# A vision tower with routed experts: down products turned round, and four waits moved

**Profiler page.** One profiled execution on the slowest core, in us unless ns is written; L12 is line 12 of the kernel. 1 busy time (PEld: TensorE's weight loads), 2 busy tenths in 40 slices (PEclk: granted clock), 3 DMA queues, 4 the chain that ended last, 5 costly groups with the idle time before them and its releaser, 6 DMA issues.

```text
span 370.8 us, 6371 instructions
## 1 busy us (share of the span) xinstructions
PE 328.4 (89%) x2656; PEld 279.4 (75%) x2656; DVE 136.1 (37%) x398; ACT 82.9 (22%) x185; POOL 58.4 (16%) x79
## 2 busy tenths in 40 slices
PE   8998988796999989999999899589689799999930
PEld 8986667575875979999999777566578569799930
DVE  0187466914363131151111113456762643311102
ACT  1023532451232011111111123010001450233310
POOL 7327000000027200041000017200000006000023
PEclk9999999999889999999999999989857989999995
DMA  7599999951502452555553332030000001668212
GB/s 226 161 419 378 420 426 414 425 227 59 193 8 60 130 194 82 185 194 191 193 194 141 140 137 68 21 127 4 0 2 0 1 2 45 214 191 285 101 32 81
DMA packets 15730, 59.06 MB, mean 159 GB/s; under 512 B 2970, under 2 KB 8488, under 8 KB 13142
## 3 DMA queue, kind: packets, MB, share of 16 engines
q1 hardware_dynamic: 12910, 55.41, 40.6%
q0 software_dynamic: 1920, 2.53, 2.6%
q10 hardware_dynamic: 872, 0.73, 0.7%
HBM read 38.48 MB, written 20.15 MB: 158 GB/s over the span
## 4 chain that ended last, share of the span: by engine, by line
PE 29%; issue 29%; DMA 19%; DVE 8%; POOL 7%; SPq 6%; ACT 1%; POOLq 0%; ACTq 0%; DVEq 0%
DMA yd<-zero_rows 11%; PE PS L766 7%; PE PS L764 7%; PE PS L798 7%; SPq L394 5%; DMA row_sb<-in_rows 4%; POOL yg L550 4%; PE PS L571 2%; DMA row_raw<-in_a_row 2%; DMA yg<-yd,slot 2%; POOL xd L542 2%; PE PS L1024 1%; PE PS L995 1%; DVE am L1643 1%; DVE stats L1246 1%
## 5 line engine op out<-in xcount | busy, mean ns | idle before, releaser
L798 PE MATMUL PS<-ring,hid 128*119 128x192 f32 (+3 forms) x528 | 93.3, 335 | 0.0
L798 PEld LDWEIGHTS PS<-ring,hid 128*119 128x119 f32 (+3 forms) x528 | 83.8, 172 | 6.4 <-issue 1.0
L1444 DVE SCALAR_TENSOR_TENSOR hid<-PS,act_out 128x480 f32<-128x480 f32 (+2 forms) x34 | 20.1, 591 | 68.2 <-ACT act_out L1130 68.2
L542 POOL DMA_INDIRECT xd<-xn,slot x15 | 16.7, 1113 | 149.8 <-DVE slot L1524 145.9
L764 PE MATMUL PS<-xg,ring 128*128 128x160 f32 (+2 forms) x288 | 35.6, 292 | 1.8 <-DVE xg L1538 1.8
L764 PE MATMUL PS<-xt,ring 128*128 128x238 f32 (+3 forms) x144 | 33.2, 419 | 2.4 <-ACT ysb L1153 1.1
L1130 ACT ACTIVATE act_out<-PS 128x480 f32<-128x480 f32 (+2 forms) x34 | 17.7, 520 | 77.2 <-PE PS L766 77.2
L764 PEld LDWEIGHTS PS<-xg,ring 128*128 128x128 f32 (+1 forms) x288 | 32.5, 190 | 2.6 <-DVE xg L1538 2.6
L766 PE MATMUL PS<-xt,ring 64*128 64x238 f32 (+3 forms) x144 | 33.8, 435 | 0.0
L550 POOL DMA_INDIRECT yg<-yd,slot x15 | 16.7, 1114 | 101.8 <-SPq L462 52.1
L1138 ACT ACTIVATE hid<-PS,ring 128x128 f32<-128x128 f32 (+2 forms) x72 | 23.5, 413 | 40.3 <-PE PS L766 40.3
(11 more groups left out here) (198 smaller groups left out, 357.1 us busy)
## 6 DMA issues: line engine op xcount, KB each, us to landing
ring<-in_sw SPq DMA_DIRECT2D x10, 1728.0 KB, 7.3
ring<-in_ge SPq DMA_DIRECT2D x10, 1155.0 KB, 5.5
xd<-zero_rows SPq DMA_DIRECT2D x1, 4320.0 KB, 44.0
yd<-zero_rows SPq DMA_DIRECT2D x1, 4320.0 KB, 41.3
xd<-zero_rows SPq DMA_DIRECT2D x1, 3840.0 KB, 25.6
yd<-zero_rows SPq DMA_DIRECT2D x1, 3840.0 KB, 34.1
patch_sb<-in_patches SPq DMA_DIRECT2D x6, 297.5 KB, 9.6
xe<-xd SPq DMA_DIRECT2D x8, 120.0 KB, 2.7
```

The lines of the kernel that those rows point to most:

```text
L542: g.indirect_dma_start(out=xd[r][:, :], out_offset=places(r, j, t), in_=xn[0:rows_of(t), t, :], in_offset=None).then_inc(dispatched[r], 16)
L798: last = mm(out_ap, hid[:, hb, i, at:at + n], w[:, base + i * D:base + (i + 1) * D], start=start and i == 0, stop=i == FC - 1, skip_group_ ...
L1444: v.scalar_tensor_tensor(out=hid[:, u.index % 2, c_:c_ + u.chunks, 0:width], in0=chunk2(PS[:, UPB[pair], 0:u.chunks * width], width), scal ...
```

**Timings so far.**

- Time, median of 3: 371.38 us (370.22 to 373.23)
- The profiled execution's own time: 372.61 us
- Span of its core: 370.8 us
- Granted TensorE clock, mean share of full: 0.946
- TensorE busy: 328.4 us (89%)
- VectorE busy: 136.1 us (37%)
- ScalarE busy: 82.9 us (22%)
- GpSimd busy: 58.4 us (16%)
- DMA packets: 15730, 59.06 MB

**Task.**

```python
def _swiglu_all(x, gw, uw, dw):
    g = jnp.einsum('th,eih->tei', x, gw)
    u = jnp.einsum('th,eih->tei', x, uw)
    h = jax.nn.silu(g) * u
    return jnp.einsum('tei,ehi->teh', h, dw)          # 192 -> 768 -> 192, 8 routed experts
...
routed_all = _swiglu_all(x, routed_gate, routed_up, routed_down)
routed_out = jnp.einsum('teh,te->th', routed_all, combine)   # two experts per token
shared_all = _swiglu_all(x, shared_gate, shared_up, shared_down)
shared_out = shared_all.sum(axis=1) / NS                     # two shared experts
out = (shared_out + routed_out).reshape(B, S, H)
```

```python
inv = gamma / jnp.sqrt(var + BN_EPS)
return x * inv + (beta - mean * inv)
```

**Modification.**

1. The down product of a gated expert took the hidden values as the stationary operand (80 tokens at a time) and the weights as the moving one (192 columns), so that results came out by token. Now the weights are stationary, in 128 and 64 columns, and the 160 tokens move; the 64-column products of even and odd chunks write to different halves of the partitions. ScalarE copies the result, features by tokens, to `y_cols`; TensorE turns it back with an identity, and a doubled identity adds the two halves. ScalarE then copies to `ysb` as before.
2. The hidden step 1 of `SHARED1` comes ahead of the turning back of the last expert; waits for the further rounds are inside their branch.
3. The norm rows are fetched from ScalarE's queue, without the wait for the zero fills, and VectorE reads them between the two parts of the MLP's join.
4. Routed results are combined for tiles 0 and 1 before their part is normalised, and for tiles 2 to 4 between the parts.
5. SyncE issues the store of an expert's results ahead of the next weight load.
6. VectorE copies the tokens of expert 1 ahead of the last hidden product of expert 0.

```diff
         def expert(r, k):
+            sp.wait_ge(ye_ready, EXPERTS * r + k + 1)
+            sp.dma_start(rows_at(yd, r, (k + r) * ROWS[r]),
+                         ysb[0:ST[r], k % 2, 0:STILES[r], :]).then_inc(stored_y[r][k % 2], 16)
             n = ROUTED[r][k].load + RING
             if n < LOADS:
                 load(n)
-            sp.wait_ge(ye_ready, EXPERTS * r + k + 1)
-            sp.dma_start(rows_at(yd, r, (k + r) * ROWS[r]),
-                         ysb[0:ST[r], k % 2, 0:STILES[r], :]).then_inc(stored_y[r][k % 2], 16)
...
-            sp.wait_ge(attended, 2)
-            sp.wait_ge(zero_stored, 64)
-            sp.dma_start(row_raw[:, :, :, :].rearrange("p a b d -> p (a b d)"),
-                         a1_row.rearrange("a b d -> (a b d)").partition_broadcast(TT)).then_inc(a1bn_in, 16)
...
# TensorE, expert_down
-                for i in range(STILES[r]):
-                    last = down(PS[0:ST[r], output_bank(k), i * D:(i + 1) * D], ring[:, slot_of(u.load), :],
-                                down_base(u.gated), u.index % 2, i * ST[r], ST[r], i == 0)
+                w, bank = ring[:, slot_of(u.load), :], output_bank(k)
+                if r:
+                    down(PS[0:ST[1], bank, 0:D], w, DN_G, u.index % 2, 0, ST[1], True).then_inc(down_done, 1)
+                    return
+                cap = CAP[0]
+                for i in range(FC):
+                    at = DN_S + i * D
+                    mm(PS[:, bank, 0:cap], w[:, at:at + D0], hid[:, u.index % 2, i, 0:cap], start=i == 0, stop=i == FC - 1,
+                       skip_group_check=True)
+                for i in range(FC):
+                    at, half = DN_S + i * D + D0, slice(i % 2 * D1, (i % 2 + 1) * D1)
+                    last = mm(PS[half, bank, cap:2 * cap], w[:, at:at + D1], hid[:, u.index % 2, i, 0:cap], start=False,
+                              stop=i >= FC - 2, skip_group_check=True)
+                tiled[0] = False
                 last.then_inc(down_done, 1)
+            def outputs_back(k):
+                cap, st, y = CAP[0], ST[0], y_cols[:, k % 2, :]
+                tiled[0] = False
+                pe.wait_ge(y_cols_ready, k + 1)
+                for i in range(STILES[0]):
+                    transpose(PS[0:st, output_bank(k), i * D:i * D + D0], y[:, i * st:(i + 1) * st], 128)
+                for i in range(STILES[0]):
+                    last = mm(PS[0:st, output_bank(k), i * D + D0:(i + 1) * D],
+                              y[:, cap + i * st:cap + (i + 1) * st], ident_two[:, :], start=True, stop=True, skip_group_check=True)
+                last.then_inc(y_turned, 1)
...
                         expert_down(0, k - 1)
                         if k < EXPERTS - 1:
                             tokens_of(0, k + 1)
+                        outputs_back(k - 1)
                     expert_step(0, k, 1)
...
             expert_down(0, EXPERTS - 1)
+            step(SHARED1[0], 1, xt[:, :, 0:BLK], BLK)
+            outputs_back(EXPERTS - 1)
             n_far = count_of_rounds(pe, 0)
-            pe.wait_ge(hid_done, SHARED1[0].first + 1)
-            pe.wait_ge(ye_ready, EXPERTS)
-            further_rounds(pe, 0, n_far, further_unit)
-            for s in range(1, SHARED1[0].steps):
+            with pe.If(n_far):
+                pe.wait_ge(hid_done, SHARED1[0].first + 2)
+                pe.wait_ge(ye_ready, EXPERTS)
+                each_further(pe, 0, n_far, further_unit)
+            for s in range(2, SHARED1[0].steps):
                 step(SHARED1[0], s, xt[:, :, 0:BLK], BLK)
# ScalarE
+            def output_columns(k):
+                act.wait_ge(down_done, ROUTED[0][k].index + 1)
+                s.activation(y_cols[:, k % 2, :], PS[:, output_bank(k), 0:2 * CAP[0]], ACT.Copy).then_inc(y_cols_ready, 1)
...
             deviation(1, 1)
+            act.wait_ge(attended, 2)
+            act.dma_start(row_raw[:, :, :, :].rearrange("p a b d -> p (a b d)"),
+                          a1_row.rearrange("a b d -> (a b d)").partition_broadcast(TT)).then_inc(a1bn_in, 16)
             hidden(MLP[0], 0)
...
             dense(MLP[1])
+            deviation(2, 0)
+            part_out(2, 0)
             act.wait_ge(bn_var, 1)
             s.activation(col_std[:, :], col_ve[:, :], ACT.Sqrt)
             s.activation(row_std[:, :, :], row_ve[:, :, :], ACT.Sqrt).then_inc(bn_std, 1)
-            deviation(2, 0)
-            part_out(2, 0)
# VectorE
-            def add_and_normalise(units, stage):
+            def add_and_normalise(units, stage, between):
                 dve.wait_ge(down_done, units[0].index + 1)
...
                 layer_input(h, stage, 0)
                 dve.wait_ge(tile_down, stage - 1 if stage == 2 else 2)
+                between()
                 c.link(add_bank(1))
...
-            dve.wait_ge(a1bn_in, 32)
-            v.tensor_scalar(col_ve[:, :], col_raw[:, 4, :], LN_EPS, None, ALU.add)
-            v.tensor_scalar(row_ve[:, :, :], row_raw[:, :, 4, :], LN_EPS, None, ALU.add).then_inc(bn_var, 1)
+            def spread_of_norms():
+                dve.wait_ge(a1bn_in, 32)
+                v.tensor_scalar(col_ve[:, :], col_raw[:, 4, :], LN_EPS, None, ALU.add)
+                v.tensor_scalar(row_ve[:, :, :], row_raw[:, :, 4, :], LN_EPS, None, ALU.add).then_inc(bn_var, 1)
...
-                elif k < EXPERTS - 1:
+                if k < EXPERTS - 1:
                     tokens_out(0, k + 1)
                 hidden(u, 1)
-                if k == 0:
-                    tokens_out(0, k + 1)
...
-            for j in range(2):
-                for t in range(NT):
-                    dve.wait_ge(collected[0][t], 32)
-                    c.mark(combine(0, j, t))
-                c.settle()
-            add_and_normalise(SHARED1, 3)
+            combine_tiles(PARTS[0])
+            add_and_normalise(SHARED1, 3, lambda: combine_tiles(PARTS[1]))
```

More of the change, by code:

```diff
@@ L145, in tower_kernel @@
         ident = sb("ident", [128, 128])
+        ident_two = sb("ident_two", [128, D1])
         ident_b = sb("ident_b", [128, 128], BF16)
@@ L245, in tower_kernel @@
         ysb = sb("ysb", [128, 2, 2, D])
+        y_cols = sb("y_cols", [128, 2, 2 * CAP[0]])
         xfar = sb("xfar", [128, 2, D])
@@ L327, in tower_kernel @@
         xg_done = sem("xg_done"); xg_ready = sem("xg_ready")
-        ye_ready = sem("ye_ready"); stored_y = [[sem(f"stored_y{r}_{b}") for b in range(2)] for r in range(2)]
+        y_cols_ready = sem("y_cols_ready"); y_turned = sem("y_turned"); ye_ready = sem("ye_ready"); stored_y = [[sem(f"stored_y{r}_{b}") for b in range(2)] for r in range(2)]
         collected = [[sem(f"collected{r}_{t}") for t in range(NT)] for r in range(2)]
@@ L358, in count_of_rounds, with each_further @@
             return eng.value_load(rounds[0:1, r:r + 1], min_val=0, max_val=ROUNDS[r] - 1)
+        def each_further(eng, r, n, unit):
+            with eng.Fori(0, n) as q:
+                with eng.Fori(0, EXPERTS) as k:
+                    unit(r, q, k)
         def further_rounds(eng, r, n, unit):
             with eng.If(n):
-                with eng.Fori(0, n) as q:
-                    with eng.Fori(0, EXPERTS) as k:
-                        unit(r, q, k)
+                each_further(eng, r, n, unit)
         block = ctx.enter_context(nc.Block())
@@ L509, in _ @@
                             pattern=[[TOKENS, GROUP], [0, TOKENS]], channel_multiplier=-1)
+            c.link(g.memset(ident_two[:, :], 0.0))
+            for base in (0, -D1):
+                c.link(g.affine_select(out=ident_two[:, :], in_=ident_two[:, :], compare_op=ALU.not_equal, fill=1.0,
+                                       base=base, pattern=[[-1, D1]], channel_multiplier=1))
             g.iota(expert_id[:, :], pattern=[[1, 10]], base=0, channel_multiplier=0,
@@ L1144, in dense @@
                     hidden(u, st)
+            def output_columns(k):
+                act.wait_ge(down_done, ROUTED[0][k].index + 1)
+                s.activation(y_cols[:, k % 2, :], PS[:, output_bank(k), 0:2 * CAP[0]], ACT.Copy).then_inc(y_cols_ready, 1)
             def outputs(k):
-                act.wait_ge(down_done, ROUTED[0][k].index + 1)
+                act.wait_ge(y_turned, k + 1)
                 if k >= 2:
                     act.wait_ge(stored_y[0][k % 2], 16 * (k // 2))
-                n = STILES[0]
-                s.activation(ysb[0:ST[0], k % 2, 0:n, :], chunk2(PS[0:ST[0], output_bank(k), 0:n * D], D),
-                             ACT.Copy).then_inc(ye_ready, 1)
+                s.activation(ysb[0:ST[0], k % 2, 0:STILES[0], :], chunk2(PS[0:ST[0], output_bank(k), 0:STILES[0] * D], D), ACT.Copy).then_inc(ye_ready, 1)
             def further_unit(r, q, k):
@@ L1203, in _ @@
                 if k:
+                    output_columns(k - 1)
                     outputs(k - 1)
@@ L1206, in _ @@
             hidden(SHARED1[0], 0)
+            output_columns(EXPERTS - 1)
+            hidden(SHARED1[0], 1)
             outputs(EXPERTS - 1)
```

(26 more changed lines are left out.)

**Forecast.** TensorE was taken to bound most of the span. Savings of 4.5 + 4.8 + 1.3 + 6.3 = 16.9 us off 371.4 gave 354.5, predicted as 355 us, range 351 to 361.

**After the run.** New time over old: 0.9554, so faster.

| | Before | After |
|---|---|---|
| Median time | 371.73 us (370.22 to 373.23, 4 runs) | 355.61 us (353.95 to 356.80, 4 runs) |
| Ratio | | 0.9554 (95% interval 0.9508 to 0.9601) |
| Span of the profiled execution | 370.8 us | 352.2 us |
| TensorE busy | 328.4 us | 318.3 us |

A forecast was written before the change was run, and what follows sets the result against it.

The forecast's parts named there:

- The norm rows: After the MLP: reading the rows later and fetching them earlier frees TensorE's idle time and half pace, 4.5 us.
- The 0.5 us: After the MLP: about 0.5 us taken off the saving for ScalarE's issue of the transfer ahead of its first Gelu.
- The turned down product: Eight gated experts: weights stationary and tokens moving save 0.55 us seven times and 0.9 at the last, 4.8 us.
- The 0.55: Net saving per gated expert, seven times, after turning back (about 0.45 us) and waiting for ScalarE's copy (about 0.35).
- That the 64-column products pair up: Gated experts: six products with 64 output columns overlap and take 0.92 us; one after another, 3.5 us per down product.
- The earlier token copy and the moved hidden step: Experts: copying expert 1's tokens earlier saves 0.7 us, the hidden step ahead of the last copy 0.6; 1.3 together.
- The join: After the routed experts: store ahead of load and tiles 0 and 1 combined first remove idle and half pace, 6.3 us.
- the price of the store ahead of the load: Last expert's store: issued ahead of the weight load, it lets gathers start near 214 us on the old clock, not 220.49.
- The way to 374 us: Not-faster case: 64-column halves run in turn, rows land behind zero fills, awaited gathers come late; 0.02 slower, 0.04 within 1%.

**Why the prediction was right.**

The forecast was 355 us, between 351 and 361, against 371.4 before; the kernel took 355.61 us, 0.9554 of before (0.9508 to 0.9601). The main cause of the gain is that TensorE, which bounds the kernel, no longer sits idle at two joins and so no longer runs at half pace behind them. With the third layer's norm rows fetched late and waited for as before, and all else as changed, the kernel took 362.3 us, 6.7 more. With the routed results combined for all tiles ahead of the first, it took 360.1 us, 4.5 more. The turned down products are third: with them as before it took 358.6 us, 3.0 more. Issuing stores ahead of weight loads gave nothing: 355.8 us without it.

**The norm rows, put at 4.5 us: right in kind, and in size as far as single executions tell.** The forecast took 3.4 us of idle time and 1.6 us of half pace from the trace, less 0.5 for issuing the transfer from ScalarE. The stage, from the MLP's first down product to expert 0, took 51.13 us before and 46.88 in three of the four other executions of the same code, 4.3 less; with the rows put back it took 52.57, 5.7 more, with 3.66 us of idle time and 12 products in 4.05 instead of 2.12 us. The 0.5 us did not come about: the issue took 0.28 us of ScalarE's queue at 69.96 us, and the first Gelu began at 71.57 us, where it had begun at 71.69. Which half of the edit does it, the earlier transfer or the later reading, was not run. That the half pace is TensorE's clock after idleness was not shown by the forecast; it is shown by filling the wait with small products while the rows stayed late. TensorE then idled 0.63 us, the same 12 products took 2.12 us, and the kernel took 360.2 us, 2.1 less.

**The turned down product, put at 4.8 us: the term that was mis-sized, 3.5 us by the trace.** The two parts of the product were right: 1.73 and 0.97 us against 1.77 and 0.92. An expert's period fell by 0.48 us (9.65 to 9.17) where 0.55 was said. The 0.55 is not the sum of its own terms: by starts the old product took 3.97 us (140.74 to 144.71), 3.90 in later experts, and 1.77 + 0.92 + 0.45 + 0.35 = 3.49 off that leaves 0.4 to 0.5. Turning back took 0.53 us instead of 0.45, and the wait for the copy 0.19 instead of 0.35, which nearly cancel. The last expert but one was counted like the others, but it gained nothing (the interval from its down product to the next went from 9.15 to 9.13 us): no token transposes lie there to cover ScalarE's copy, and TensorE waited 0.54 us for it. From the last down product on, 0.63 us were gained where 0.9 was said.

**That the 64-column products pair up: shown in part.** With the three products of the lower half ahead of the three of the upper, the twelve instructions took 1.29 us instead of 0.97. Neighbours in different halves therefore overlap more than neighbours in one; whether it is their weight loads (1.06 instead of 0.74 us for the twelve, the same difference) or the products themselves is open. The forecast had said 3.5 us for a product without pairing, which makes 1.7 us for the twelve, and 1.29 is less; the rest of their cheapness is not explained by the order.

**The earlier token copy and the moved hidden step, put at 1.3 us: 1.5.** It is what remains of the 5.03 us of the experts' stage beside the product's 3.50. The two parts were off in opposite ways. The copy, put at 0.7, cut a wait of 1.14 us to 0.65, 0.5 less. That leaves about 1.0 for the moved step and waits, put at 0.6: TensorE had waited 1.07 us for ScalarE's last copy, and no longer does.

**The join, put at 6.3 us: the size was right (6.46), the reason half wrong.** The forecast gave two causes together: the store ahead of the load, so that gathers start sooner, and tiles 0 and 1 combined first. Combining by parts alone is 5.36 of the 6.46 us. The gathers began 8.28 us ahead of the shared expert's down products before, and 9.30 after, and that is worth 1.10. Even this came not from the order of issue: with the stores behind the loads again they still began 9.30 us ahead. The step that failed is the price of the store ahead of the load. The forecast read rightly that the load held the last store: with the down products as before and the store issued 0.37 us ahead of the load, the gathers began 9.77 us after the start of the last down product, where they had begun 12.65 us after it. But the change itself puts a hidden step between load and store. With the load first they are now issued 3.93 us apart instead of 0.52, and by then 1.06 of the load's 1.18 MB had been moved, so that the order has nothing left to gain. The gathers also came later than was said: near 214 us in the trace before is 6.2 us after the start of the last down product (207.84), and in the changed kernel they began 9.95 us after it (208.34 less 198.39). It cost nothing, since the first part waits for tiles 0 and 1 alone.

**The way to 374 us did not come about.** It needed the rows to land behind the zero fills, but at 87.29 us VectorE waited for TensorE and not for them; and it needed gathers that are waited for.

The terms add up to 16.9 us, and the medians differ by 16.1. That they come so close is in part luck: the turned product was put 1.3 us too high, and the smaller misses do not all point the same way. The two profiled spans differ by 18.6, of which about 1.6 is a stretch near 100 us in which this one execution was granted the full clock (1.00), where others with the same code there were granted 0.66 to 0.67.

**What to carry to other kernels.**

Where a wait stands ahead of a join that works by parts, ask of each part what it needs: VectorE's wait for data of the second part, or of a later layer, cost TensorE 3.4 to 4.7 us and another 1.3 to 1.9 us at the lower clock behind each. Price the order of two transfers by the distance at which they will be issued after the change, not before it: at about half a microsecond it moved the gathers by 2.9 us, at 3.93 by nothing. When an extra copy between engines is put on TensorE's path, look for each place where nothing lies beside it: there 0.54 us of wait took back a whole expert's gain.

**What the runs showed of the hardware that was not expected.**

- TensorE's granted clock fell not only behind idleness. In the router's stage, some of whose products are small (8 to 10 columns), three executions of the changed stage were granted 0.66 to 0.67 from 100 to 105 us, with about 3 us at the lower level (0.51 from 101.4 to 104.3 us in one of them); TensorE had sat idle for 0.87 us just before 99.9 us. One execution had the same idle time and was granted 1.00. Another, with the results combined for all tiles at once, was granted 0.50 from 98.0 to 100.8 us though TensorE had been busy since 87 us, and the run that had been kept at work just before was granted 0.78 from 97.0 to 104.6 us. What makes the difference is open. The same code thus takes 1.6 us more or less from one execution to another.
- Twelve 64-column product instructions over 160 columns took 0.97 us with neighbours in different halves of the output partitions and 1.29 us with six for one half ahead of six for the other; twelve of 128 columns took 1.73 us.
- A store of 120 KB took 6.7 us to land when issued 0.52 us behind a load of 1155 KB, and 1.8 us when issued 3.93 us behind it, when 1.06 of that load's 1.18 MB had been moved. Issued 0.37 us ahead of such a load it took 1.8 us in the changed kernel and 3.8 us with the down products as before; why the same order gave both is open.
